# First attention of an eight-stage block: loading merged into it, four probability buffers, one exponent per head with the maximum subtracted and the sum taken on VectorE

### What is the reference?

```python
x = x + _L0_xattn_ref(_layernorm(x, axis=-1), ctx_4096, mask, position_bias, ln_weight, w_q, w_k, w_v, w_out)

def _L0_xattn_ref(hidden_states, key_value_states, attention_mask, position_bias, ln_weight, w_q, w_k, w_v, w_out):
    x = _rmsnorm(hidden_states, ln_weight)
    h_q = (x @ w_q.T).reshape(b, lq, H, DH)
    h_k = (key_value_states @ w_k.T).reshape(b, lk, H, DH)
    h_v = (key_value_states @ w_v.T).reshape(b, lk, H, DH)
    score = jnp.einsum('bqhd,bkhd->bhqk', h_q, h_k) + position_bias[None]
    m = attention_mask[:, None]
    score = jnp.where(m, score, -jnp.inf)
    score = jax.nn.softmax(score, axis=-1)
    score = jnp.where(m, score, 0.0)
    attn = jnp.einsum('bhqk,bkhd->bqhd', score, h_v).reshape(b, lq, H * DH)
    return hidden_states + attn @ w_out.T
```

### What does the change do?

The load phase is gone, and the first attention has a function of its own. It loads x and the context in two halves on ScalarE's DMA queue while the weights come on SyncE's, in the order values, keys, queries; the first group has its own order of steps, in which Y splits a first weight piece, C a context piece, M makes the moments of a half of x, and X normalises, transposes and splits one tile. Only four tiles of normalised x are in flight, and TensorE transposes them between jobs. All values of a group are kept, probabilities have four buffers, transposes and heads share two banks in turn, and the output projection has two banks. The exponent is one instruction of 128x512 a head; VectorE subtracts the maximum before it and sums behind it.

```diff
-def load_phase(nc, G, d):
...
+FIRST_GROUP = (
+    "aC0 Y0 aC1 Y1 aC2 Y2 aC3 Y3 aV0 Y4 aV1 aM0 Y5 aV2 Y6 aV3 Y7 aX0 aK0 Y8 aX1 Y9 aK1 Y10 aX2 bC0 bC1 bC2 bC3 aX3 "
+    "Y11 bV0 bM0 aQ0 aQ1 aS0 bX0 aK2 aE0 aS1 aN0 aQ2 bX1 aE1 aT0 aK3 aN1 bX2 aS2 aQ3 aT1 bX3 aE2 bK0 aN2 aS3 aT2 W0 "
+    "bQ0 aE3 W1 bK1 aN3 bS0 W2 bQ1 aT3 W3 bE0 bK2 aA0 bN0 bS1 aA1 aO0 bE1 aA2 aO1 bN1 aA3 ")
+EVERY_GROUP = (
+    "aK0 aQ0 W0 aK1 aS0 W1 aQ1 aE0 aV0 aN0 aS1 W2 aV1 aE1 aT0 aK2 aN1 W3 aQ2 aT1 aV2 aS2 aK3 aE2 aQ3 aN2 aV3 aT2 "
+    "aS3 bK0 aE3 bQ0 aN3 bK1 bS0 aT3 bQ1 bE0 aA0 bN0 bS1 aA1 bK2 bE1 aO0 aA2 bV0 bN1 aO1 aA3 ")
+REST_OF_GROUP = (
+    "bQ2 bT0 aO2 bS2 bT1 bK3 bE2 bQ3 bN2 W4 bV1 W5 bT2 bS3 W6 bV2 bE3 bN3 W7 W8 aO3 W9 bT3 W10 bV3 bA0 W11 bA1 W12 "
+    "bO0 bA2 W13 bO1 bA3 W14 bO2 W15 bO3 ")
...
+def first_attention_phase(nc, G, d):
...
+    STAGES, NW = 4, 16
+    PROJ, SCORE, TURN, OUT = 0, 2, 4, 6
+    P_RING, H_RING, K_RING = 4, 2, 2
...
+        def turn_bank(steps, step):
+            return TURN + [s for s in steps if s[1] in "TA"].index(step) % 2
...
+        @block.sync
+        def _(sp):
...
+            for n in range(NY):
+                (name, _), c = first_piece(n)
+                load(name, 0, c, n, n % STAGES)
...
+        @block.tensor
+        def _(pe):
...
+                    if steps is FIRST and half == 0 and n == 0:
+                        place = {"V": 0, "K": C, "Q": 2 * C}[kind]
+                        pe.wait_ge(w_ready, place + c + 1)
+                    if steps is FIRST and n == 0 and kind == "V":
+                        pe.wait_ge(ctx_out, half * C + c + 1)
...
+                        if at_start and n == 0 and kind == "Q":
+                            pe.wait_ge(xn_out, HB * (half + 1))
...
+            group(0, FIRST, True)
+            with pe.Fori(1, NG) as g:
+                group(g, REST, True)
...
+        @block.scalar
+        def _(a):
+            for c in range(C):
+                a.dma_start(ctx_raw(0, c), d["ctxT"][c][:, 0:HALF]).then_inc(ctx_in[c], 16)
+            a.dma_start(half_of(G.x, 0), d["x"][0:HB].rearrange("b p d -> p b d")).then_inc(x_in[0], 16)
+            a.dma_start(G.ident[:], d["ident"]).then_inc(ident_in, 16)
+            a.dma_start(ln_w[:], d["ln_w"].partition_broadcast(P)).then_inc(table_in, 16)
+            a.dma_start(half_of(v, 1), d["ctxT"][:, :, HALF:TOK].rearrange("c p t -> p c t")).then_inc(ctx_in[C], 16)
+            a.dma_start(half_of(G.x, 1), d["x"][HB:B].rearrange("b p d -> p b d")).then_inc(x_in[1], 16)
...
+                    elif kind == "E":
+                        a.wait_ge(max_ready, g * HEADS + i + 1)
+                        pj = probs[:, i % P_RING, :]
+                        nc.scalar.activation(pj, pj, ACT.Exp).then_inc(exp_done, 1)
...
+        @block.vector
+        def _(dve):
...
+                        step(nc.vector.tensor_tensor(pj, sc, bias[:, n, :].unsqueeze(1).to_broadcast([P, HB, P]),
+                                                     ALU.add))
...
+                        step(nc.vector.tensor_tensor(pj, pj, half_of(mask_add, half), ALU.add))
+                        step(nc.vector.tensor_reduce(neg_max[:, n, :], pj, AX.X, ALU.max, negate=True))
+                        nc.vector.tensor_tensor(pj, pj, neg_max[:, n, :].unsqueeze(2).to_broadcast([P, HB, P]), ALU.add
+                                                ).then_inc(max_ready, 1)
+                    elif kind == "N":
...
+                        step(nc.vector.tensor_reduce(sums[:, n, :], pj, AX.X, ALU.add))
+                        step(nc.vector.reciprocal(recip[:, n, :], sums[:, n, :]))
+                        nc.vector.tensor_tensor(recip[:, n, :], recip[:, n, :], half_of(row_kept, half), ALU.mult
+                                                ).then_inc(recip_ready, 1)
...
 PHASES = [
-    lambda nc, G, d, out: attention_phase(nc, G, d, L0),
+    lambda nc, G, d, out: first_attention_phase(nc, G, d),
...
-        load_phase(nc, G, d)
```

More of the change, by code:

```diff
@@ L1554, in _ @@
                                                    op0=ALU.mult, op1=ALU.add).then_inc(added, 1)
-L0 = Attention(
-    "l0", groups=8, dh=128, shared_kv=False, on_latents=False, scale=1.0, bias=True, mask="bool", rope=False,
-    order="aQ0 aK0 W0 aQ1 aK1 aS0 aQ2 aS1 aE0 aN0 aK2 aE1 W1 aQ3 aK3 aS2 aN1 aT0 aE2 aN2 W2 bQ0 bK0 aS3 aT1 "
[3 rows of a table removed]
 L1 = Attention(
@@ L1576, with in_steps @@
           "bA1 W8 bO0 bA2 bO1 bA3 bO2 bO3 W9")
+FIRST_GROUP = (
[3 rows of a table added]
+EVERY_GROUP = (
[4 more added lines that the diff above has]
+    "bO0 bA2 W13 bO1 bA3 W14 bO2 W15 bO3 ")
+def in_steps(order):
+    out = []
+    for word in order.split():
+        half, name = ("ab".index(word[0]), word[1:]) if word[0] in "ab" else (0, word)
+        out.append((half, name[0], int(name[1:])))
+    return out
```

342 lines of the change are left out of this document (added), and 3 rows, old and new, of the table order.

### Where does the old version spend its time?

The page is one execution under the profiler, slowest core; times in us unless marked ns, Lnnn a source line. Parts: engine busy times, 40 slices in busy tenths (PEclk is TensorE's granted clock), DMA queues, the critical chain, the costliest instruction groups (busy, mean ns, idle before and its releaser), DMA issues. The chain is left out here.

```text
span 2626.2 us, 34970 instructions
## 1 busy us (share of the span) xinstructions
PE 2424.2 (92%) x11760; PEld 1963.3 (75%) x11760; DVE 1178.3 (45%) x2003; ACT 924.6 (35%) x2401; POOL 895.5 (34%) x681
## 2 busy tenths in 40 slices
PE   2999999999999979998999998769999999998999
PEld 1888888888888868886777776557777777776687
DVE  5223222232222344435444445766666676666422
ACT  3344444444443321114443443443343443334000
POOL 4132221322213157752222222025434443433442
PEclk9999999999999989999999998779999999999999
DMA  3020110211102032211000001111011110100111
GB/s 127 21 61 28 48 51 17 60 28 48 50 18 60 0 112 96 96 32 40 25 12 21 24 0 36 33 47 41 28 36 36 36 32 25 34 24 17 53 47 44
DMA packets 55354, 107.89 MB, mean 41 GB/s; under 512 B 7568, under 2 KB 12176, under 8 KB 55184
## 3 DMA queue, kind: packets, MB, share of 16 engines
q1 hardware_dynamic: 52288, 96.38, 12.5%
q0 software_dynamic: 3024, 11.01, 1.2%
HBM read 105.27 MB, written 2.10 MB: 41 GB/s over the span
## 5 line engine op out<-in xcount | busy, mean ns | idle before, releaser
L501 POOL TENSOR_TENSOR l_probs<-l_probs,l_recip 128x512 f32<-128x512 f32 (+1 forms) x160 | 193.8, 1211 | 763.1 <-DVE l_recip L821 449.7
L64 PE MATMUL ps<-l_wo_hi,l_heads_hi 128*128 128x512 f32 (+1 forms) x640 | 262.0, 409 | 29.5 <-DVE all_x L839 23.7
L64 PE MATMUL ps<-all_xn_hi,l_wq_hi 128*128 128x512 f32 (+1 forms) x640 | 261.3, 408 | 2.2 <-ACT l_q L662 2.2
L67 PE MATMUL ps<-all_xn_hi,l_wq_lo 128*128 128x512 f32 (+1 forms) x640 | 253.9, 397 | 0.0
L68 PE MATMUL ps<-all_xn_lo,l_wq_hi 128*128 128x512 f32 (+1 forms) x640 | 253.7, 396 | 0.0
L68 PE MATMUL ps<-l_wo_lo,l_heads_hi 128*128 128x512 f32 (+1 forms) x640 | 251.2, 393 | 0.0
L67 PE MATMUL ps<-l_wo_hi,l_heads_lo 128*128 128x512 f32 (+1 forms) x640 | 250.0, 391 | 0.0
L684 ACT ACTIVATE l_probs<-l_probs,l_neg_max 128x128 f32<-128x128 f32 x512 | 199.6, 392 | 121.2 <-DVE l_neg_max L809 65.6
L832 DVE TENSOR_TENSOR l_heads_lo<-ps,l_heads_hi 128x512 fp32r<-128x512 f32 (+1 forms) x160 | 110.0, 688 | 280.3 <-ACT l_heads_hi L698 278.9
L839 DVE TENSOR_TENSOR all_x<-all_x,ps 128x512 f32<-128x512 f32 x160 | 109.8, 686 | 268.5 <-PE ps L68 268.4
L698 ACT CAST l_heads_hi<-ps 128x512 fp32r<-128x512 f32 (+1 forms) x160 | 93.7, 586 | 299.3 <-PE ps L68 249.8
(11 more groups left out here) (301 smaller groups left out, 5631.4 us busy)
## 6 DMA issues: line engine op xcount, KB each, us to landing
l_stage<-in_l_wq SPq DMA_DIRECT2D x64, 256.0 KB, 2.6
l_stage<-in_l_wo SPq DMA_DIRECT2D x64, 256.0 KB, 2.6
glu_scales<-in_glu_scale SPq DMA_DIRECT2D x21, 512.0 KB, 4.1
glu_stage<-in_glu_w POOLq DMA_DIRECT2D x21, 512.0 KB, 5.1
l_stage<-in_l_wk SPq DMA_DIRECT2D x40, 256.0 KB, 2.6
l_stage<-in_l_wv SPq DMA_DIRECT2D x40, 256.0 KB, 2.6
moe_stage<-in_experts SPq DMA_DIRECT2D x32, 256.0 KB, 2.6
l_stage<-in_l_wq SPq DMA_DIRECT2D x16, 192.0 KB, 2.4
```

The source lines that it names most:

```text
L64: ins = nc.tensor.matmul(out, wh, xh, start=first, stop=False)
L67: nc.tensor.matmul(out, wl, xh, start=False, stop=False)
L501: nc.gpsimd.tensor_tensor(pj, pj, recip[:, n, :].unsqueeze(2).to_broadcast([P, HB, NK]), ALU.mult).then_inc(probs_ready, 1)
```

### How fast was the old version?

| | before |
|---|---|
| median of three runs | 2624.53 us |
| profiled execution | 2627.88 us, span 2626.2 us |
| TensorE busy | 2424.2 us (92%) |
| VectorE busy | 1178.3 us (45%) |
| ScalarE busy | 924.6 us (35%) |
| GpSimd busy | 895.5 us (34%) |
| mean granted clock of TensorE | 0.974 |
| score plus bias on VectorE, 128x512 (L796) | 689 ns each |
| exponent on ScalarE, 128x128 (L684) | 392 ns each, four a head |

### Faster or slower?

Run time went down by 1.3%.

The changed kernel takes 2591.36 us (median of four, 2590.42 to 2593.64) against 2626.51 us for the kernel before in the same comparison: a ratio of 0.9866, interval 0.9847 to 0.9886, so 35 us faster.

What follows compares the result with a forecast made beforehand. The prediction took TensorE to set the pace of the first attention, busy 108.36 of a group's 110 us. Its sum was 2624.5 - 28 (head) - 4 (steady groups) = 2592 us, between 2573 and 2610 in 8 cases of 10.

Steps and rivals of the forecast that it cites:

- The head: Start of the first attention: TensorE begins with values and keys, context, x and weights load together; gain 28 us.
- the last of the twelve weight splits: Head: GpSimd's twelve low halves of the weights, up to 1.60 us each, the last at 38 us.
- the first query job: Head: starts at 40 us, behind seven value and key jobs worth about 19.6 us.
- the empty time: Head: TensorE's time without work before the first query job falls from 55.7 to about 20.5 us.
- 6 us for transposes and waits: Head: 6 us given back for the second half's transposes and waits, no longer hidden.
- 1 us for the clock: Head: 1 us given back for a lower clock during broken work.
- the single output bank: Steady groups: TensorE waited 7.0 us for it; a second output bank and second transpose bank should remove most.
- new waits of adjacent short steps: Near a steady group's end: three adjacent short steps may wait again, leaving a gain of 4 us.
- VectorE's two further passes and ScalarE's saving: Softmax of each head: VectorE's passes, 0.69 us each, 11 us a group, and ScalarE's saving lie in slack.
- strongest way to a slower kernel: Each of 64 heads holds TensorE 0.69 us: 44 us lost against 32 gained, 2636 us; slower had chance 0.05.
- the steady term: Steady groups of the first attention: 4 us gained from the further output and transpose banks.

### Why was the prediction right in its time, and where two of its terms were not?

**The main cause.** The kernel is faster because TensorE starts real work at 9.63 us instead of 55.68. Value and key jobs need no normalised x, and run while x is normalised; and the first weights arrive together with x and the context. Of 34.1 us at the end of the first attention, 29.5 were there by the second group. With the order alone undone (all of x normalised before the first projection) the kernel took 2615.70 us instead of 2591.36; with the first weights alone asked for late, 2603.49; with both undone, 2628.44 against 2628.47 for the kernel before. The two shares, 24.3 and 11.6 us at the end of the attention, add up to the 36.1 of both within 0.2. They are more than the 29.5 us won, because the new head without both is 6.7 us slower than the old one: TensorE then waits 8.8 us between the two halves of x.

**The head, step by step.** The prediction put the last of the twelve weight splits at 38 us, the first query job at 40 and seven jobs ahead of it. Measured: the split ends at 39.93, the query job starts at 42.34, with seven jobs ahead. The job just before it ran at the slow pace, 0.43 us a product, as TensorE had been waiting piecewise for normalised tiles (0.98 and 2.24 us); the granted clock was 0.55 in the window of 36 to 43 us, and twelve products at 0.43 instead of 0.23 are the 2.4 us between the end of the split and the query job. So the empty time fell to about 22.7 us (42.34 less 19.6), a gain of 33.0 us where the prediction had 35.2; behind that point some 3.5 us were lost again where it allowed 7 (6 us for transposes and waits, 1 us for the clock). 28 us were predicted, 29.5 measured. The Trainium skill's "TensorE: Matmul & The Clock Gate", section "What's actually happening", gives a cold engine 1.2 GHz and a warm one 2.4. The trace agrees: 0.43 and 0.23 us a product are nearly a factor of two.

**The steady groups: right sum, wrong terms.** The prediction took most of the 7.0 us that TensorE's waits named for the single output bank, set new waits of adjacent short steps against it, and came to 4 us; measured were 3.1 us in six groups and 1.5 in the last. Yet putting one bank back cost 14.0 us at the end of the attention and 14.7 in the median (1.64 us a group). The waiting rows held half of it: each handover loses more than its idle row, and two of three handovers in a group's end show no idle at all, because the modelled end of the heads' step (probabilities times values) covers the gap. So in the new order of steps the second bank is worth about 14 us, and that order without it is about 8 us worse than the old one in the seven looped groups: with one output bank the new group lasts 110.53 us, the old one 109.43. The starts of TensorE's instructions in one group account for that 1.1 us: 0.83 us is a new wait for the heads' low halves, as two short heads' steps now stand directly ahead of an output job, and 0.23 us is one more handover that meets the busy bank. So the new wait of adjacent steps was foreseen, but taken too small: 0.83 us a group is about 6 us in seven groups, where the allowance was at most 3. This reading of the starts was not tested by a run with another order. The Trainium skill's "Perfetto Trace Analysis", section "Matmuls", asks for independent groups to rotate through banks so that one's evacuation overlaps the next one's products; the 14 us agree. Its section "Identifying the Most-Contended Engine" says that TensorE's busy share does not tell how near the engine is to its best, as pipelined instructions look smaller in a trace. The trace agrees: the busy time in 110 us was 108.4 in groups of 109.4 us and 108.5 in groups of 108.9.

**The softmax: slack, except where the head is tight.** The prediction called VectorE's two further passes and ScalarE's saving neutral. In the steady groups they were: with the old softmax a group took 109.05 us instead of 108.9. In the first group they were not: VectorE works in order, so the first head's sum stood behind the whole score work of the second head and began 2.5 us after its exponent was ready. TensorE waited 3.55 us instead of 1.03 for the first transposes and then ran its next four products slowly; that makes 3.8 us, and the first group lost 5.1, 3.9 net of what the other groups gained; with the old softmax the kernel took 2588.20 us. The medians alone do not separate the two kernels (their intervals overlap), the two traces do. The step that failed is that both lie in slack, for one of eight groups. The prediction's strongest way to a slower kernel, 0.69 us lost at each of 64 heads, did not come.

**The four probability buffers** were not priced in the prediction. They bring nothing: with two the kernel took 2589.40 us, and the marks of the trace stayed within about 0.2 us. In this order the transposes of a head stand before the scores of the head two further on.

**The sum.** 2592 us were predicted and 2591.36 measured. The head carried it, by the mechanism that was predicted. That the steady term came out at 4.6 us for 4 is luck: the bank was worth twice what its waits named, and the new order took more of it back than was allowed. In the head two misses nearly cancel: the gain up to the query job was 2 us smaller than predicted, and the loss behind it 3.5 us smaller. The softmax's 5 us in the first group, priced at nothing, lie within the allowance for waits there.

### What carries over to other kernels?

Look at what the bound engine could do before the first dependency is ready: jobs that need only raw inputs belong in front. Here seven such jobs, 19.6 us at the full pace, were worth 24 us, and asking for their weights early another 12. Price a missing bank from the starts on either side of each handover, not from the idle column: here that is 1.64 us a group against 0.9 named. A step that was moved can also bring a new wait: look for it in the same starts. When work moves to an in-order engine, check the first head of the first group as well as the steady state, as there is nothing yet to cover its longer chain.

### What did the runs show of the hardware?

- The exponent of 128x512 with nothing per partition takes 0.63 us; one of 128x128 with a bias takes 0.39 us, and reading out its sum (ACTIVATION_READ_ACCUMULATOR) 0.19 us. The two overlap in part: in the first head of the kernel with the old softmax the four exponents start 0.39 to 0.40 us apart, and all four with their sums take 1.65 us. The Trainium skill's "ScalarE: Activation LUTs", section "What ACT_TABLE_LOAD costs", gives 186 ns + 0.833 ns an element without pointer operands (613 ns for 512) and 280 ns + 0.833 with a bias pointer (387 ns for 128); the trace agrees with both within 20 ns.
- TensorE had worked almost without a gap and at 0.23 us a product from 42.3 to 56.1 us. Behind the wait of 3.55 us that followed, its next products came 0.43 us apart, for about 2 us; behind 1.03 us at the same place they stayed at 0.23.
- Loads from two queues side by side reached no higher rate than those of the one queue before: at most 418 GB/s in a half microsecond of the first 20 us, against 442. The early weights took from the share of x: its halves landed 12.8 us after they were asked for (median), and 9.5 us with the first weights asked for late. VectorE's first statistics of x start at 13.39 us instead of 10.81 in the kernel before, where x was asked for first; now the context's first half is ahead of it. That was no loss, as TensorE already worked at 9.63.
